# A gated recurrent block with two feed-forward parts on eight Trainium2 cores: ten row tiles transposed by TensorE, row loads queued behind stores, a gate product moved within its step, and the second layer norm in two VectorE passes

## The chip, the cores and the metric

The kernel runs on all 8 cores of one Trainium2 chip. Each core takes one of the eight batch entries, a matrix of 4096 rows and 1024 columns in float32, and holds all weights itself; the cores exchange nothing. The metric is the time on the device of the slowest core, in microseconds (us). TensorE does matrix products, VectorE and ScalarE the work on tiles, GpSimd small arithmetic and its own DMA queue, SyncE only issues DMAs.

## What is computed

The reference, cut to what matters. The gate biases, linear biases and layer-norm vectors are inputs too, and the kernel honours them.

```python
x = x + ln(A(ln(x)))            # ln without gain and shift, along the 1024 columns
x = x + ln(F(ln(x)))

def A(x):                       # per batch entry
    h = ln(x) * g1 + b1
    v, o = h @ Wv + bv, sigmoid(h @ Wo + bo)
    log_f, log_i = logsigmoid(h @ Wf + bf), logsigmoid(h @ Wi + bi)      # one per row
    c = cumsum(log_f)
    scores = exp(log_i_row + c_col - c_row, causal)
    scores = scores / (sum(scores) + 1e-6)
    x = x + o * (scores @ v)
    m = leaky_relu((ln(x) * g2 + b2) @ W1 + b1c) ** 2                    # 3072 columns
    return x + m @ W2 + b2a

def F(x):                       # W1c, W2c: sums of 32 chosen low-rank products out of 256
    return gelu(x @ W1c) @ W2c                                            # 4096 columns
```


## The kernel before, in words

Each engine runs its own program, written out by hand, and the engines meet at semaphores. Tiles are 128 rows by 1024 columns; there are 32 of them (`NT`). The stages follow each other:

**Start.** SyncE (from L302) loads constants, row tiles and the weights Wv and Wo in 8 chunks each, in the order of the list `START` (L247). `x3` means: load row tile 3 (SyncE), its statistics (VectorE), its normed rows in bfloat16 and its own normed copy in place (`rows_of_h` on ScalarE, L1075). `v` and `o` are weight chunks: VectorE adds them into a bias row (`chunk`, L795), ScalarE scales them into bfloat16 (`scale_w`, L1083). `t` is the transpose of a tile of normed rows by the DMA engines (`cols_of_h`, L264), issued by SyncE, which waits there for ScalarE. Between them lies the choice of the 32 low-rank pairs (`topk_...`), whose sums TensorE makes in banks psD and psB.

**The attention loop**, 32 steps k. The causal scores factor into row and column terms, so a step needs only its own tile and a running state. TensorE (L668 to L690): `num(k)` is the product with the scores inside the tile, `state(k)` the tile's share of the state, both in psC; `proj_v(k+1)` and `proj_o(k+1)` are 16 matmuls each, in psA and psB; every fourth step has the gates of the next four tiles (`gate_z` at its end, `gate_cols` and `gate_bc` in the following step, in psE). From step 5 one or two `compose` of 16 matmuls each build the weight W1c of the last stage, in psD; 47 of 64 stand in the loop. VectorE (L950 to L996): adds bias (`evac_o`), adds state (`ab`), statistics of tile k+7 (`AHEAD` = 7), product with the output gate, state update (`s_S`), the residual sum that ends the step (L989), then `evac_v`. ScalarE: tanh, the copies of `compose` results (`evac`, L1116) into two staging tiles `wst` that are stored to memory, the exponentials of the gates, `rows_of_h(k+7)`. GpSimd: the reciprocal roots (`rstd`), the gathers of low-rank factors (`gather_a`, L421, and `gather_b`, L431), casts of W1 and W2 through memory. `gather_a` fills one of two buffers `sga`, which ScalarE scales (`scale_a`) at the head of steps 1, 2, 5 and 6.

SyncE's queue in a step is the part that the change is about:

```python
            for k in range(NT):
                if k + 8 < NT:
                    load_x(k + 8)
                if k + AHEAD < NT:
                    cols_of_h(k + AHEAD)
                ...
                e.wait_ge(s_xb, k + 1)
                e.dma_start(xb_d[k * 128:(k + 1) * 128, :], xs[k % XR]).then_inc(s_xst[k % XR], 16)
```

There are nine row buffers (`XR`), so tile k+8 takes the buffer that the store of step k-1 reads. Queue entries are issued in order: whatever waits holds all behind it.

**The tail**: the last 17 `compose`, while W1 and W2 come in and the second norm of the first four tiles is made. GpSimd gathers the last block's factors behind compositions 48 to 51, and only then makes the four rstd of the second norm.

**The first feed-forward**, 8 groups g of four tiles. `up(g)` (L694): 24 column blocks of 8 matmuls over 512 rows, into four banks; ScalarE copies each into one of four tiles `prel`, VectorE applies the leaky pass (L1048) and squares the odd blocks (L1053), ScalarE the even ones, in order. `down(u)` (L706): 48 matmuls a tile; its first tile of a group follows the squares block by block. In `up(g)` the second norm of the next group is made: statistics (VectorE, `stats_h2`, L997), scale and shift by mean and root (ScalarE, L1166), times gain (GpSimd, `scale_h2`, L442), plus shift (VectorE, `shift_h2`, L1009), transpose by DMA.

**The second composition** (W2c) and **the second feed-forward** follow, from some 1387 us and 1616 us on core 6.

## Time and profile before

| what | us |
|---|---|
| median of 3 runs | 2509.03 (2504.34 to 2510.81) |
| the profiled execution, its own time | 2514.05 |
| its span on the slowest core (core 6) | 2512.5 |
| spans of the other cores | 2469.2 to 2496.8 |
| TensorE busy with matmuls, core 6 | 2322.6 (92%) |
| VectorE busy | 966.8 (38%) |
| ScalarE busy | 748.0 (30%) |
| GpSimd busy | 454.4 (18%) |

All figures but the first two are of one profiled execution. The median is over whole executions; the profiled one took 5 us more than it. Busy time overlaps between engines, and TensorE's 92% is an average: its idle time lies almost wholly in the first 800 us. In the profile PE is TensorE, DVE VectorE, ACT ScalarE, POOL GpSimd and SP SyncE; L989 is line 989 of the kernel; a release arrow names what an engine waited for.

### The profile page before, as it was taken

To read this page: it belongs to the slowest core of one execution; us is meant where nothing else is said; L and a number is where in the kernel's file an instruction comes from. 1 tells how busy PE (TensorE), PEld (TensorE's weight loads), DVE (VectorE), ACT (ScalarE), POOL (GpSimd) and SP (SyncE) were. 2 spreads that over 40 slices of the span, in tenths; PEclk is the share of its full clock that TensorE was granted. 3 is DMA by queue.
4 is the path that set the end of the run, shared out by engine and by line. 5 is a ranking of instruction groups with operands and counts; after the bars stand their busy time and mean duration, and the time that the engine had idled before them with its cause. 6 is when DMAs were issued, how large, how long until landed. Compare 5 with 4: busy or idle time off the path is not lost.

```text
span 2512.5 us, 30710 instructions; the slowest of 8 cores (2469.2 to 2512.5 us)
## 1 busy us (share of the span) xinstructions
PE 2322.6 (92%) x10772; PEld 1045.9 (42%) x10772; DVE 966.8 (38%) x1567; ACT 748.0 (30%) x1019; POOL 454.4 (18%) x494
## 2 busy tenths in 40 slices
PE   3679898879989999999999999999999999999998
PEld 2224344334334444444444444444444444444443
DVE  7656566534277777677765100001001010100101
ACT  4433333311334344334434311222121312212130
POOL 1222122101234334333432211000000000000000
PEclk8889999889999999999999999999999999999999
DMA  7789899757733443443335745311102110111101
GB/s 220 174 182 148 167 146 139 137 103 208 223 109 119 137 115 100 133 137 90 123 117 170 194 104 132 83 34 51 51 34 67 34 67 23 62 47 37 51 18 51
DMA packets 167624, 272.66 MB, mean 109 GB/s; under 512 B 108081, under 2 KB 108081, under 8 KB 164017
## 3 DMA queue, kind: packets, MB, share of 16 engines
q1 hardware_dynamic: 150578, 199.38, 28.0%
q0 software_dynamic: 12288, 62.92, 14.6%
q10 hardware_dynamic: 4608, 8.39, 1.0%
q8 instruction: 90, 1.47, 0.3%
q14 instruction: 60, 0.49, 0.1%
HBM read 224.52 MB, written 79.69 MB: 121 GB/s over the span
## 4 chain that ended last, share of the span: by engine, by line
PE 73%; DMA 13%; DVE 5%; issue 3%; ACT 2%; SPq 1%; POOL 1%; DVEq 0%; ACTq 0%; POOLq 0%
PE psC L756 9%; PE psB L767 9%; PE psA L767 9%; DMA xb_scr<-xs 6%; PE psA L717 6%; PE psB L717 6%; PE psC L702 5%; PE psD L756 4%; PE psE L756 4%; PE psC L740 4%; PE psD L621 3%; DMA xs<-x 3%; PE psE L702 2%; PE psD L702 2%; PE psE L740 2%
## 5 line engine op out<-in xcount | busy, mean ns | idle before, releaser
L776 DVE BATCH_NORM_STATS2 st<-psA 128x6 f32<-128x512 f32 x16 | 11.2, 699 | 780.0 <-PE psA L767 780.0
L621 PE MATMUL psD<-blk,resw 128*128 128x512 bf16 x848 | 210.4, 406 | 36.8 <-ACT wst L1121 36.8
L756 PE MATMUL psC<-xnT,w1c_b 128*128 128x512 bf16 x1024 | 231.5, 379 | 1.2 <-ACT w2c_b L1225 1.2
L417 POOL TENSOR_TENSOR mva<-mva,powc 128x1 f32<-128x1 f32 x64 | 45.7, 713 | 1025.3 <-DVE mva L793 1025.3
L767 PE MATMUL psA<-w2c_b,gT 128*128 128x512 bf16 x1024 | 223.6, 379 | 0.0
L767 PE MATMUL psB<-w2c_b,gT 128*128 128x512 bf16 x1024 | 223.6, 379 | 0.0
L1048 DVE SCALAR_TENSOR_TENSOR prel<-prel 128x512 f32<-128x512 f32 x192 | 182.1, 964 | 76.1 <-ACT prel L1202 76.1
L702 PE MATMUL psC<-h2T,w1a_b 128*128 128x512 bf16 x768 | 182.1, 392 | 17.3 <-ACT prel L1202 16.0
L717 PE MATMUL psA<-w2a_b,mT 128*128 128x512 bf16 x768 | 171.5, 382 | 9.9 <-ACT mT L1207 5.6
L717 PE MATMUL psB<-w2a_b,mT 128*128 128x512 bf16 x768 | 168.4, 379 | 0.0
L756 PEld LDWEIGHTS psC<-xnT,w1c_b 128*128 128x128 bf16 x1024 | 100.1, 98 | 122.3 <-issue 1.7
L767 PEld LDWEIGHTS psA<-w2c_b,gT 128*128 128x128 bf16 x1024 | 100.3, 98 | 120.7
L767 PEld LDWEIGHTS psB<-w2c_b,gT 128*128 128x128 bf16 x1024 | 100.0, 98 | 121.0
L621 PEld LDWEIGHTS psD<-blk,resw 128*128 128x128 bf16 x848 | 87.5, 104 | 150.8 <-issue 64.3
L546 PE MATMUL psA<-wv_b,hT 128*128 128x512 bf16 x512 | 121.5, 392 | 20.5 <-DMA hT<-hrow 20.5
L1242 ACT ACTIVATE gT<-psC 128x512 bf16<-128x512 f32 x128 | 76.3, 597 | 211.9 <-PE psC L756 211.9
L702 PEld LDWEIGHTS psC<-h2T,w1a_b 128*128 128x128 bf16 x768 | 76.4, 100 | 116.4 <-issue 33.4
L546 PE MATMUL psB<-wo_b,hT 128*128 128x512 bf16 x512 | 122.3, 394 | 0.0
L756 PE MATMUL psD<-xnT,w1c_b 128*128 128x512 bf16 x512 | 121.0, 379 | 0.0
L756 PE MATMUL psE<-xnT,w1c_b 128*128 128x512 bf16 x512 | 120.9, 379 | 0.0
L740 PE MATMUL psC<-resw,blkb 128*128 128x512 bf16 x512 | 114.6, 382 | 4.9 <-DMA blkb<-a2t,idxu 3.0
L717 PEld LDWEIGHTS psA<-w2a_b,mT 128*128 128x128 bf16 x768 | 74.9, 98 | 104.0 <-issue 17.2
(168 smaller groups left out, 2854.9 us busy)
## 6 DMA issues: line engine op xcount, KB each, us to landing
xs<-x SPq DMA_DIRECT2D x32, 512.0 KB, 5.3
xb_scr<-xs SPq DMA_DIRECT2D x32, 512.0 KB, 8.4
xa<-xb_scr SPq DMA_DIRECT2D x32, 512.0 KB, 4.1
xr<-xb_scr SPq DMA_DIRECT2D x32, 512.0 KB, 3.8
xo<-x SPq DMA_DIRECT2D x32, 512.0 KB, 4.2
x_scr<-yb SPq DMA_DIRECT2D x32, 512.0 KB, 5.1
x1r<-x_scr SPq DMA_DIRECT2D x32, 512.0 KB, 4.1
out<-fo SPq DMA_DIRECT2D x32, 512.0 KB, 2.8
```

The source lines that it names most:

```text
L417: e.tensor_tensor(m[:, 3:4], m[:, 2:3], powc[:, 0:1], op=ALU.pow).then_inc(*po.up())
L546: mm = e.matmul(ps[:, n * 512:(n + 1) * 512], hT[t % HT][:, c * 128:(c + 1) * 128], w[:, c * 1024 + n * 512:c * 1024 + (n + 1) * 512], sta ...
L621: mm = e.matmul(cbank(j), resw[:, (i // 4) * 8192 + q * 512 + (i % 4) * 128:(i // 4) * 8192 + q * 512 + (i % 4 + 1) * 128], blk[n % 2][:, ...
L702: mm = e.matmul(fcb[j % 4], w1a_b[:, c * HA + fb * 128:c * HA + (fb + 1) * 128], h2T[g % 2][:, c * 512:(c + 1) * 512], start=(c == 0), sto ...
L717: mm = e.matmul(psAB[u % 2][:, n * 512:(n + 1) * 512], mT[:, fb * 512 + i * 128:fb * 512 + (i + 1) * 128], w2a_b[:, fb * 1024 + n * 512:fb ...
L740: mm = e.matmul(fcb[j % 4], blk2[n % 2][:, q * 512 + (fb % 4) * 128:q * 512 + (fb % 4 + 1) * 128], resw2[:, h * 8192 + q * 512:h * 8192 + ...
L756: mm = e.matmul(fcb[j % 4], w1c_b[:, o:o + 128], xnT[g % 2][:, c * 512:(c + 1) * 512], start=(c == 0), stop=(c == 7))
L767: mm = e.matmul(psAB[u % 2][:, n * 512:(n + 1) * 512], gT[:, fb * 512 + i * 128:fb * 512 + (i + 1) * 128], w2c_b[:, fb * 1024 + n * 512:fb ...
L776: v.bn_stats(st[p][:, 0:6], src[:, 0:512]).then_inc(*dv.up())
L1048: v.scalar_tensor_tensor(pr, pr, 0.01, pr, op0=ALU.mult, op1=ALU.max).then_inc(s_lk, 1)
L1242: a.activation(gT[:, fb * 512:(fb + 1) * 512], fcb[i % 4], AF.Gelu_apprx_tanh).then_inc(s_ge, 1)
```

## The change

It has these parts.

- Tiles 0 to 9 are transposed by TensorE (`to_cols`): 8 blocks of 128 by 128 against an identity, into psD (tiles 0 to 4, before the loop) or psC (tiles 5 to 9, in steps 0 to 4, between proj_v and proj_o, after a wait on the state update). ScalarE copies the result out (`take_cols`). In steps 1 to 5 `num` waits for that copy. SyncE's transposes begin with tile 10.
- `AHEAD` and the number of transposed tiles `HT` fall from 7 to 6; the 2 KB that this frees is a third staging tile `wst`.
- SyncE: the row load of tile k+8 stands behind the store of step k. Tiles 6, 7 and 8 are loaded ahead of the loop, with no wait for the choice of pairs. Tiles 4 and 5 are handled between the Wo chunks.
- The sums of the choice of pairs move from psD to psB; the second bias product now comes ahead of `proj_o(0)`.
- `gate_cols` stands after `compose` and `state` of its step, not ahead of them.
- `gather_a` goes out in steps 0, 2, 4 and 6 (before 0, 1, 4, 5), `scale_a` at the end of steps 1, 3, 5 and 6; the second block's four gathers all stand in step 7.
- The second norm: `center_h2` on VectorE subtracts the mean and multiplies by the gain, `shift_h2` multiplies by the root and adds the shift. ScalarE's pass and GpSimd's product go. GpSimd makes the first four roots ahead of the last block's gathers.
- The second composition's last four gathers stand together, one tile earlier for two of them.

The diff, cut to its core:

```diff
-AHEAD = 7
-HT = 7
+AHEAD = 6
+HT = 6
+TP = 10
...
-    wst = [arena(f"wst{p}", 1024, BF16, 198.0625 + 2 * p) for p in range(2)]
+    wst = [arena(f"wst{p}", 1024, BF16, (198.0625, 200.0625, 154)[p]) for p in range(3)]
...
-    START = ["x0", "v0", "v1", "v2", "v3", "x1", "v4", "v5", "v6", "v7", "x2", "x3", "o0", "t0", "o1", "t1",
-             "o2", "o3", "t2", "o4", "t3", "o5", "o6", "o7", "x4", "x5", "x6", "t4", "t5", "t6"]
+    START = ["x0", "v0", "v1", "v2", "v3", "x1", "v4", "v5", "v6", "v7", "x2", "x3", "o0", "o1", "x4",
+             "o2", "o3", "x5", "o4", "o5", "o6", "o7"]
...
-            load_x(7)
+            for t in (6, 7, 8):
+                load_x(t)
             for k in range(NT):
-                if k + 8 < NT:
-                    load_x(k + 8)
-                if k + AHEAD < NT:
+                if TP <= k + AHEAD < NT:
                     cols_of_h(k + AHEAD)
...
                 e.wait_ge(s_xb, k + 1)
                 e.dma_start(xb_d[k * 128:(k + 1) * 128, :], xs[k % XR]).then_inc(s_xst[k % XR], 16)
+                if k >= 1 and k + 8 < NT:
+                    load_x(k + 8)
...
-            def scale_h2(u):
-                e.wait_ge(s_h2x, u + 1)
-                e.tensor_tensor(xa[u % 3], xa[u % 3], g2bc, op=ALU.mult).then_inc(s_h2g, 1)
...
-                if k in (0, 1, 4, 5):
-                    q = (0, 2, 0, 0, 4, 6)[k]
+                if k in (0, 2, 4, 6):
+                    q = k
                     gather_a(q)
                     gather_a(q + 1)
...
+            for u in range(4):
+                rstd1(mv2[u % 2], s_var2, u + 1, s_rs2)
             for j in range(max(NLOOP, 48), 52):
                 gather_after(j)
-            e.wait_ge(s_g2, 32)
-            for u in range(4):
-                rstd1(mv2[u % 2], s_var2, u + 1, s_rs2)
-                scale_h2(u)
...
+            def to_cols(t, ps):
+                e.wait_ge(s_h, t + 1)
+                if t >= 1:
+                    e.wait_ge(s_te, t)
+                for c in range(8):
+                    tr = e.transpose(ps[:, c * 128:(c + 1) * 128], hrow[t % 3][:, c * 128:(c + 1) * 128], idb)
+                tr.then_inc(s_tm, 1)
...
+                if 1 <= k and k + 4 < TP:
+                    e.wait_ge(s_te, min(k + 5, NT))
...
                 num(k)
-                if k % 4 == 3 and k + 1 < NT:
-                    gate_cols((k + 1) // 4)
                 if j < COMP0[k + 1]:
                     compose(j)
                     j += 1
                 if k + 1 < NT:
                     state(k)
                     if k % 4 == 3:
+                        gate_cols((k + 1) // 4)
                         gate_bc((k + 1) // 4, 0)
                     proj_v(k + 1)
+                    if k + 5 < TP:
+                        e.wait_ge(s_S, k + 1)
+                        to_cols(k + 5, psCt)
...
+            def center_h2(u):
+                v.scalar_tensor_tensor(xa[u % 3], xa[u % 3], mv2[u % 2][:, 0:1], g2bc, op0=ALU.subtract,
+                                       op1=ALU.mult).then_inc(s_h2x, 1)
...
-                v.tensor_tensor(h2row[u % 2], xa[u % 3], bb2bc, op=ALU.add).then_inc(s_h2, 1)
+                v.scalar_tensor_tensor(h2row[u % 2], xa[u % 3], mv2[u % 2][:, 3:4], bb2bc, op0=ALU.mult,
+                                       op1=ALU.add).then_inc(s_h2, 1)
...
-                    if fb in (10, 15, 20) and g + 1 < NG:
-                        shift_h2(4 * (g + 1) + fb // 5 - 2)
+                    if fb % 5 == 0 and fb and g + 1 < NG:
+                        center_h2(4 * (g + 1) + fb // 5 - 1)
+                    if fb % 5 == 2 and fb >= 7 and g + 1 < NG:
+                        shift_h2(4 * (g + 1) + fb // 5 - 1)
...
+            def take_cols(t, ps):
+                a.wait_ge(s_tm, t + 1)
+                if t >= HT:
+                    a.wait_ge(s_o, t - HT + 1)
+                a.activation(hT[t % HT], ps, AF.Copy).then_inc(s_te, 1)
...
-                if k in (1, 2, 5, 6):
-                    q = (0, 0, 2, 0, 0, 4, 6)[k]
-                    scale_a(q)
-                    scale_a(q + 1)
...
+                if k + 5 < TP:
+                    take_cols(k + 5, psCt)
...
+                if k in (1, 3, 5, 6):
+                    q = (0, 0, 0, 2, 0, 4, 6)[k]
+                    scale_a(q)
+                    scale_a(q + 1)
...
-            def rows_of_h2(u):
-                a.wait_ge(s_rs2, u + 1)
-                m = mv2[u % 2]
-                a.activation(xa[u % 3], xa[u % 3], AF.Identity, bias=m[:, 4:5], scale=m[:, 3:4]).then_inc(s_h2x, 1)
```

## Rows read from the trace of the kernel before

**Rows 1.** The head of the page: span of the slowest core, and of the others.

```profile
span 2512.5 us, 30710 instructions; the slowest of 8 cores (2469.2 to 2512.5 us)
```

**Rows 2.** Windows, core 6: busy (xinstructions) of PE, PEld, DVE, ACT, POOL; clock, DMA share, GB/s.

```profile
85.00:200.00 115.00, 77.58 (x368) 33.68 (x367) 62.89 (x115) 45.46 (x45) 28.17 (x27) 0.84 0.90 191
1616.00:2512.00 896.00, 884.21 (x4096) 400.71 (x4096) 92.28 (x160) 191.83 (x289) 26.01 (x64) 1.00 0.14 45
```

**Rows 3.** The chain that ended last, core 6, near 425 us: start, length, what.

```profile
425.06 27.13 DMA xb_scr<-xs
...
452.25 5.11 DMA xs<-x
```

**Rows 4.** Waits, core 6, 66 to 700 us: total, times, longest.

```profile
DVE st L776 <- DMA xs<-x: 70.2, 11, 14.6
...
ACT wst L1121 <- DMA w1c_scr<-wst: 43.0, 4, 25.3
...
PE psD L621 <- ACT wst L1121: 36.8, 5, 15.5
...
PE psE L584 <- DVE lg L828: 21.1, 7, 3.1
```

**Rows 5.** L989, cores 6 and 2 whole, core 3 five steps: min/median/max ns, first to last.

```profile
L989 DVE SCALAR_TENSOR_TENSOR xs<-ab,dn,xs x32: 1275/1277/1283, 79.2 to 611.7; 128x1024 f32<-128x1024 f32 x32
...
L989 DVE SCALAR_TENSOR_TENSOR xs<-ab,dn,xs x32: 1274/1278/1283, 79.8 to 565.1; 128x1024 f32<-128x1024 f32 x32
...
L989 DVE SCALAR_TENSOR_TENSOR xs<-ab,dn,xs x5: 1273/1276/1279, 349.2 to 411.4; 128x1024 f32<-128x1024 f32 x5
```

**Rows 6.** Windows of two up phases, core 6, columns as in rows 2.

```profile
862.50:909.50 47.00, 43.63 (x194) 19.06 (x193) 38.25 (x57) 25.95 (x38) 20.39 (x16) 0.96 0.30 93
1304.30:1345.90 41.60, 41.60 (x194) 18.86 (x193) 30.44 (x44) 24.90 (x37) 8.79 (x8) 1.00 0.21 67
```

**Rows 7.** Tile xa, core 6, one up phase: ns min/median/max.

```profile
L1169 ACT ACTIVATE xa<-xa,mva x4: 1225/1228/1242, 880.5 to 913.4; 128x1024 f32<-128x1024 f32 x4
...
L444 POOL TENSOR_TENSOR xa<-xa,g2bc x4: 2351/2358/2365, 881.9 to 914.7; 128x1024 f32<-128x1024 f32 x4
...
L1009 DVE TENSOR_TENSOR h2row<-xa,bb2bc x4: 1218/1218/1221, 889.5 to 919.0; 128x1024 bf16<-128x1024 f32 x4
```

**Rows 8.** Timeline of PE, core 6, steps 2 and 3: start, length.

```profile
100.53 0.99 PE L569 MATMUL psE<-wpr,hT 128*128 128x2 bf16 x32
101.38 3.61 PE L546 MATMUL psB<-wo_b,hT 128*128 128x512 bf16 x16
```

**Rows 9.** Window of one early step, core 6, columns as in rows 2.

```profile
79.24:89.39 10.15, 5.88 (x16) 1.99 (x17) 9.43 (x16) 3.34 (x3) 4.74 (x4) 0.66 0.68 163
```

**Rows 10.** Landing of hT transposes (L268), then of sga gathers (L428), core 6.

```profile
DMA to landing us min/median/max: 2.8/8.8/32.8
...
DMA to landing us min/median/max: 7.5/9.5/20.4
```

**Rows 11.** L432, last block's gathers, core 5: issue, then landing.

```profile
L432 POOL DMA_INDIRECT blk<-b1t,idxu x4: 943/943/946, 578.1 to 588.5; - x4
...
DMA to landing us min/median/max: 12.9/15.4/15.9
```

**Rows 12.** Timeline, core 6: POOL at 881.88, DVE at 882.42 and 918.41.

```profile
881.88 2.36 POOL L444 TENSOR_TENSOR xa<-xa,g2bc 128x1024 f32<-128x1024 f32 x1 [2.87 <-ACT xa L1169]
...
882.42 2.38 DVE L1048 SCALAR_TENSOR_TENSOR prel<-prel 128x512 f32<-128x512 f32 x1 [1.01 <-ACT prel L1202]
...
918.41 0.69 DVE L1053 TENSOR_TENSOR mT<-prel 128x512 bf16<-128x512 f32 x1 [0.17 <-DVE prel L1048]
```

**Rows 13.** Groups by line in the two up phases; the last row is the second.

```profile
L1048 DVE SCALAR_TENSOR_TENSOR prel<-prel 128x512 f32<-128x512 f32 x20 | 19.2, 971 | 5.3 <-ACT prel L1202 5.3
...
L417 POOL TENSOR_TENSOR mva<-mva,powc 128x1 f32<-128x1 f32 x3 | 2.8, 935 | 7.9 <-DVE mva L793 7.9
...
L1048 DVE SCALAR_TENSOR_TENSOR prel<-prel 128x512 f32<-128x512 f32 x23 | 15.6, 690 | 8.1 <-ACT prel L1202 8.1
```

More of the change, by code:

```diff
@@ L520, in _ @@
                     u = 4 * g + i
-                    if g == NG - 1 and i in (1, 2):
-                        gather_b2(2 * i + 2)
-                        gather_b2(2 * i + 3)
+                    if g == NG - 1 and i == 1:
+                        for q in range(4, 8):
+                            gather_b2(q)
                     if i < 3:
```

137 lines of the change are left out of this document (76 added, 61 removed).

## The prediction

> **What bounds the kernel now.** I read the page's head first. The slowest core spans 2512.5 us and the fastest 2469.2 [rows 1], and the metric is the slowest, so I follow core 6. Then the long stretches. The last one, from 1616 us to the end, is 4096 matmuls in 884.2 busy of 896 us: 0.216 us each, nothing idle, and the change does not touch it. In the first row of the same view the matmul engine is busy 77.6 of 115 us, at a mean granted clock of 0.84, while the DMA engines are 90% busy [rows 2]. So whatever can be had lies in the attention loop and in what stands around it.
>
> The chain there alternates between storing a finished row tile and loading the next: 27.13 us of xb_scr<-xs, followed at once by 5.11 us of xs<-x [rows 3]. This is the queue order of SyncE: load_x(k+8) waits until the store of step k-1 has landed, and it stands ahead of the transpose and of the store of step k. Its cost shows as VectorE waiting 70.2 us for row loads in the loop; beside it stand 43.0 us of ScalarE waiting for a w1c store, behind which the matmul engine waits 36.8 us for the staging tile, and 21.1 us of it waiting in seven places for the log gates [rows 4]. The loop's 31 steps (L989 to L989) take 532.5 us on core 6 and 485.3 on core 2; four steps with no transfer late take 62.2 us, 15.55 each, on core 3 [rows 5]. The loop is therefore limited by matmuls when transfers are on time, and by transfers otherwise.
>
> The third place is the feed-forward stage. Its up phase takes 47.0 us where the second layer norm of the next group is worked beside it, and 41.6 where it is not [rows 6].
>
> **The parts of the change, on core 6.**
>
> *Prologue.* The change takes seven transposes off SyncE, adds five transposes with five ScalarE copies, and puts tiles 4 and 5 between the weight chunks. ScalarE now waits for their statistics before it scales o2 and o4. Tile 6's statistics only move, from the prologue to step 0. Five copies of some 1.2 us, the price of a 128x1024 pass on ScalarE [rows 7], and the later bias product make the first output projection some 4 us later. In step 0 one of the eleven waits for a row load goes, as tiles 6 to 8 are now loaded early. Sum: 0, from -5 to +5.
>
> *The transposes.* Eight 128x128 blocks per tile. No row has one. A matmul of 2 columns beside a 128-column weight paces at 0.99/32 = 0.03 us and one of 512 columns at 3.61/16 = 0.226 [rows 8]; a 128-column one lies between, so a tile costs 0.25 to 1.8 us, and I take 0.6, near the quarter of the wide one. In steps 0 to 4 they stand between proj_v and proj_o behind a new wait on the state update (s_S), and num waits for the copy. One step between is VectorE-bound: 9.43 us busy of 10.15 [rows 9]. Matmul path: evac_o and acc 2.5, state 0.4, proj_v 3.5, wait for the state some 1.3, transposes 0.6, proj_o 3.5: 11.8, so 12 us. Step 2 adds 2.5, as gate_z(1) waits for tile 7's copy; the gates of step 3 add 2. Five steps: 65 us, 13 each, where core 6's mean step is 532.5/31 = 17.2 [rows 5].
>
> *Loads and stores.* load_x(k+8) now stands behind the store of step k. The need: store plus load must fit in two steps and 5 us, 36 us, where before they had one step and 5 us, 20. The chain's worst pair is 32.2 [rows 3]. So the 70.2 us of waits nearly vanish; what is late next is the gather or the transposed tile, whose lead falls from seven steps to six. A transposed tile is needed one step, some 16 us, after issue; landing is 8.8 in the median and 32.8 at most [rows 10], so one or two of six gate groups wait a few us.
>
> *Three staging tiles.* The store has two steps to land, not one: most of the 36.8 us goes, but it overlaps with the loads' time in the same steps.
>
> *Gate product later.* gate_cols stood ahead of the composing matmuls and held them for the log gates, 3.0 us a time. Now 16 matmuls and the state run first. Against it stands some 0.6 us in gate_bc(1), which waits for em. Seven times 2.4: 17 us.
>
> *Gathers and scalings.* scale_a now ends the step, and the last two gathers of fc1_A go out in step 6, while their scaling also stands in step 6 and holds tanh(7) on ScalarE and compose(4). They land in 7.5 to 20.4 us [rows 10]. Cover is under 10 us; the price is 10, between 0 and 18.
>
> Loop: 65 for the first five steps, then 26 steps at 15.55 are 404, less 17, plus 10, plus 15 for transfers that are late all the same on the slowest core (a third of the 50 by which its loop exceeds 31 undisturbed steps, 482). That is 477; I take 480. **-52**, bounds -17 (the gates alone) and -75 (no transfer late).
>
> *Tail of 17 compositions.* GpSimd now does the four second-norm rstd before the last block's four gathers. These went out from 578.1 to 588.5 on core 5 and landed in 12.9 to 15.9 us [rows 11]. rstd(3) waits for a reload of xa that comes behind the first shift and the big weight loads, so the gathers go out some 8 us later, and compose(56) waits. ScalarE is free of the norm rows, which gives 5 us back. Sum **+3**, from -8 to +12.
>
> *Second norm in the feed-forward.* Removed per tile: ScalarE's pass of 1.23 us, GpSimd's product of 2.36. Added: VectorE's centring pass, with two tile inputs, at the price of its STT over 1024 columns, 1.28 us [rows 5]; the add of 1.22 becomes one of the same size [rows 7]. On its face VectorE, which sets this phase, gets more work. But the leaky pass of 0.69 us takes 2.38 when it starts inside GpSimd's product: it ends with that product [rows 12]. Over an up phase it averages 971 ns against 690 without the norm [rows 13]. So each product costs VectorE 1.69 us, and it waits about 0.93 us a time for ScalarE behind the norm pass (1.01 in the row shown [rows 12], part of the 5.3 of the phase [rows 13]). The last square starts at 918.4, 55.9 after the phase's begin, 56.6 with its length; the down product, which without a stall starts after 41.4, needs it 46 matmuls, 9.9 us, later. The difference, 5.3, is the lost 5.4. After: -4*1.69 -4*0.93 +4*1.17 (issue pace), +1.1 for the last shift, now ahead of the last square: -4.7. Take 4.3 a group, seven groups: **-30**, from 0 to -38.
>
> Three leaky passes, a square and the centring, some 4 us, stand between the statistics and the shift, and GpSimd's two rstd steps take 0.94 us each [rows 13]; one hold of 1.28 more still fits. The Trainium skill, SBUF — State Buffer, section "Who interferes with whom", says a VectorE instruction with two SBUF inputs and a GpSimd one that reads SBUF exclude each other for the whole instruction, the first one winning. By that rule the new passes hold GpSimd's rstd steps back in turn, where the row above leaves it open whether GpSimd ever waits.
>
> *End.* The second composition's gathers go out earlier: 0, -4 at best.
>
> **Sum:** 0 -52 +3 -30 = -79. The profiled execution took 2514.05 us (span 2512.5 and 1.5 around it), 5 above the median of 2509.0. 2514-79 = **2435 us**.
>
> **Rivals.**
> (A) *The DMA engines are the bound.* For: 0.90 busy. Against: at core 2 the same work goes through in 47 us less. Then a removed wait comes back as a late gather or transpose; the loop gains its 17 and little more: 2470. Chance 0.20.
> (B) *The up phase does not gain*, because VectorE's added passes eat what the freed lock gives: 2465. For: sum of work nearly level. Against: the square's arithmetic. 0.17.
> (C) *No transfer late even on the slowest core*, loop at 455: 2410. 0.12.
> (D) *Cold clock.* Steps 0 to 4 have gaps; the first shown has a granted clock of 0.66 [rows 9], between the two levels, 1.2 and 2.4 GHz. If the added transposes leave it at 1.2, both projections take 3.5 us more each, for five steps: +35, 2470. 0.06. The Trainium skill, TensorE: Matmul & The Clock Gate, section "Part 4: PE-mode transpose", says transposes do not count as busy for that clock, and gives some 275 to 390 ns each; by its price a tile would be 2.2 to 3.1 us. No row shows either.
> (E) *Slower.* Place: VectorE in the up phases. If the stretching of the leaky pass is not GpSimd's doing, each of 28 tiles costs 1.28 more, and the shift behind a late rstd another 0.5; +44 to +50 in place of -30 is 2514, and with the loop at 490, 2524. It decides once a tile costs VectorE over (52-3)/28 = 1.75 us more than before. Against: start and end of the 2.38 fit to 0.1 us. 0.03.
> The forecast itself: 0.40; none of it, no change, 0.02.
>
> **How the numbers follow.** Of the terms the loop can be off by 20, the up phases by 15 up or 8 down, tail and prologue by 10. The forecast's own range is 2415 to 2460. With (A), (B), (D) and (C) it is 2402 to 2480. A change of under 0.3% is what a measurement of this kernel cannot tell. Faster 0.95, same 0.02, slower 0.03.
>
> **What would show it.** After: VectorE's waits for xs<-x in the loop under 20 us; no wait for lg at gate_cols; 31 steps in 465 to 495 us; a wait at compose(4) or tanh(7) of some 10 us; leaky passes of 0.69 us and up phases of 41.5 to 44 us; a stall ahead of compose(56). The prediction is wrong if xb_scr<-xs still leads the chain, if steps 0 to 4 take over 75 us, or if up phases stay at 47.

## The result, and the profile after

The changed kernel takes 2475.34 us in the median of four runs (2472.73 to 2477.06), the kernel before 2509.92 beside it (2504.34 to 2513.3): a ratio of 0.9863, 95% interval 0.9842 to 0.9885. The gain is 34.6 us, where 79 was forecast. All ratios here leave out those executions in which the cores of one or both dies showed a lower granted clock and took longer. Two parts of the change, the second norm and the later gate product, shorten their stages in the profile about as forecast. The new order of row loads with its shorter lead also gained, but it brought a wait with it at the end of the loop that took a large part of that gain back.

The page of the changed kernel, its slowest core (core 2): span, chain by engine, and the group of the leaky pass (busy us, mean ns | idle before). The chain of the kernel before stands behind it, by engine. Of its 13% for DMA, 6% were stores of finished row tiles (xb_scr<-xs) and 3% row loads (xs<-x); in the changed kernel the loads have 2%, and the stores are not among its costliest lines.

```profile
span 2475.4 us, 30592 instructions; the slowest of 8 cores (2427.2 to 2475.4 us)
...
PE 80%; DVE 6%; DMA 4%; issue 4%; ACT 2%; another core or an unknown queue 2%; POOL 1%; SPq 0%; DVEq 0%; ACTq 0%; POOLq 0%
...
L1082 DVE SCALAR_TENSOR_TENSOR prel<-prel 128x512 f32<-128x512 f32 x192 | 136.7, 726 | 71.3 <-ACT prel L1237 71.3
```

```profile
PE 73%; DMA 13%; DVE 5%; issue 3%; ACT 2%; SPq 1%; POOL 1%; DVEq 0%; ACTq 0%; POOLq 0%
```

The line that finishes a row tile, L989 before, is L1017 now. Its 32 executions on core 2:

```profile
L1017 DVE SCALAR_TENSOR_TENSOR xs<-ab,dn,xs x32: 1274/1278/1283, 80.2 to 592.2; 128x1024 f32<-128x1024 f32 x32
```

So the loop's 31 steps take 512.0 us, 20.5 less than the 532.5 of [rows 5]. The slowest cores stand against each other like this (before core 6, after core 2): start of the loop +1.0, loop -20.5, from tile 31 to the first up matmul 66.8 to 77.0 (+10.2), from there to the second composition 708.6 to 680.0 (-28.6), second composition +0.9, the last stage 0. The sum is -37, as the spans say.

These are two single cores. In the mean of the eight, the loop goes from 503.2 to 491.7, and the change is uneven over its steps (by the starts of L989 and L1017, mean of eight cores, us):

| steps | before | changed |
|---|---|---|
| 0 to 5 | 74.9 | 66.9 |
| 5 to 7 | 40.1 | 43.0 |
| 7 to 26 | 310.6 | 286.7 |
| 26 to 27 | 23.6 | 41.8 |
| 27 to 31 | 54.0 | 53.3 |

So some 33 us are gained and 21 are lost again, 18 of them in the one step from 26 to 27.

The waits from 66 to 700 us on core 2, for comparison with [rows 4]:

```profile
PE psE L584 <- DMA hT<-hrow: 42.7, 1, 42.7
PE psD L640 <- DMA blk<-b1t,idxu: 18.3, 2, 14.7
PE psD L640 <- ACT resw L1129: 12.7, 1, 12.7
ACT resw L1129 <- DMA sga<-a1t,idxu: 12.5, 4, 5.0
DVE st L803 <- DMA xs<-x: 11.8, 5, 5.3
```

The 70.2 us of row loads have become 11.8, and the waits of the matmul engine for the log gates (21.1) and for the staging tile (36.8) are under 2 us. But at the head stands one wait of 42.7 us that was not there: gate_z(7), at L584, for transposed columns. The timeline there:

```profile
481.75 0.78 PE L584 MATMUL psE<-wpr,hT 128*128 128x2 bf16 x24
525.19 0.36 PE L584 MATMUL psE<-wpr,hT 128*128 128x2 bf16 x8 [42.66 <-DMA hT<-hrow]
```

Of 32 gate matmuls 24 run, for tiles 28 to 30; the last eight wait for tile 31. Who fills the queues at its issue, in the timeline of all engines:

```profile
463.45 0.61 POOL L453 DMA_DIRECT2D w2b_scr<-w2a  x1
...
464.37 1.35 POOL L446 DMA_INDIRECT blk<-b1t,idxu  x1 [0.30 <-issue]
...
464.85 1.23 SPq L283 DMA_TRANSPOSE hT<-hrow  x1
465.73 1.09 POOL L453 DMA_DIRECT2D w2b_scr<-w2a  x2
466.18 7.11 SPq L346 DMA_DIRECT2D xb_scr<-xs  x1
```

GpSimd issues one cast of 512 KB a step. What holds it to its step is the rstd of the row norm ahead of it in the queue, and in some steps a gather. With the last rstd, in step 25, nothing holds it: the casts of steps 26 to 28 go out with that of step 25 (two of them begin inside this window, the last one right behind it). The lines of the transpose (L283) and of the casts (L453) from 460 to 470 us give the time to landing:

```profile
DMA to landing us min/median/max: 60.2/60.2/60.2
...
DMA to landing us min/median/max: 22.2/37.7/63.6
```

On the other cores the same transpose lands after 21.7 to 51.7 us, and the wait at gate_z(7) is 4.1 to 34.1. How full the DMA engines are shows in windows (columns as in rows 2), core 2, first of the kernel before, then of the changed one:

```profile
240.00:480.00 240.00, 226.20 (x1130) 105.00 (x1151) 152.48 (x274) 81.46 (x113) 52.09 (x60) 0.96 0.90 155
```

```profile
240.00:480.00 240.00, 231.60 (x1188) 108.83 (x1211) 162.71 (x290) 87.34 (x120) 55.24 (x63) 0.99 0.98 162
480.00:520.00 40.00, 2.53 (x33) 1.47 (x31) 0.00 (x0) 0.60 (x1) 0.00 (x0) 0.56 1.14 63
```

The DMA share rises from 0.90 to 0.98: the same transfers in less time. In the last row the matmul engine stands still while the DMA engines are busy throughout (share 1.14, though they move only 63 GB/s). Over the eight cores the share from 240 to 480 us is 0.81 to 0.93 before and 0.89 to 1.01 after. The Trainium skill, DMA: Bandwidth & Descriptors, section "Issuing engines are not separate DMA queues", says that transfers of GpSimd and SyncE run on the same 16 DMA engines and interleave there; the trace agrees: SyncE's transpose of 60.2 us lands among GpSimd's casts of 22.2 to 63.6.

In the tail, the timeline of GpSimd and of the matmul engine on core 2:

```profile
617.67 1.45 POOL L431 TENSOR_TENSOR mva<-mva,powc 128x1 f32<-128x1 f32 x1 [12.46 <-DVE mva L820]
619.29 0.75 POOL L433 TENSOR_SCALAR mva<-mva 128x1 f32<-128x1 f32 x1 [0.17 <-POOL mva L431]
620.19 1.03 POOL L446 DMA_INDIRECT blk<-b1t,idxu  x1 [0.15 <-PE psA L640]
```

```profile
616.48 7.07 PE L640 MATMUL psA<-blk,resw 128*128 128x512 bf16 x32
638.27 1.01 PE L640 MATMUL psD<-blk,resw 128*128 128x512 bf16 x2 [14.72 <-DMA blk<-b1t,idxu]
```

The last block's gathers stand behind the fourth rstd of the second norm, whose statistics come 12.46 us late, and compose(56) then waits 14.72 us for them. The up phases are what was forecast. First a window of one with the norm beside it, in the changed kernel (core 2, columns as in rows 2), then the leaky pass from 720 to 1300 us, close to seven groups, before and after, core 2:

```profile
844.70:887.50 42.80, 41.67 (x190) 18.57 (x192) 37.33 (x61) 22.91 (x35) 13.34 (x13) 1.00 0.41 111
```

```profile
L1048 DVE SCALAR_TENSOR_TENSOR prel<-prel 128x512 f32<-128x512 f32 x167 | 156.3, 952 | 46.3 <-ACT prel L1202 46.3
```

```profile
L1082 DVE SCALAR_TENSOR_TENSOR prel<-prel 128x512 f32<-128x512 f32 x162 | 112.1, 706 | 14.9 <-ACT prel L1237 14.9
```

### The profile page after: what moved, and what is told of

It is laid out like the page before. It is cut to its first block, busy times and chain, and to the rows that moved or that the text cites. A ratio compares the mean times of both kernels' runs of the same rounds, so it can differ in the third digit from the quotient of the medians.

```text
span 2475.4 us, 30592 instructions; the slowest of 8 cores (2427.2 to 2475.4 us)
## 1 busy us (share of the span) xinstructions
PE 2289.3 (92%) x10637; PEld 1045.9 (42%) x10852; DVE 956.3 (39%) x1600; ACT 722.4 (29%) x997; POOL 376.9 (15%) x462
## 4 chain that ended last, share of the span: by engine, by line
PE 80%; DVE 6%; DMA 4%; issue 4%; ACT 2%; another core or an unknown queue 2%; POOL 1%; SPq 0%; DVEq 0%; ACTq 0%; POOLq 0%
PE psC L783 9%; PE psB L794 9%; PE psA L794 9%; PE psD L640 6%; PE psB L744 6%; PE psA L744 6%; PE psE L783 4%; PE psD L783 4%; PE psB L553 4%; PE psC L767 4%; PE psC L729 4%; PE psA L553 3%; PE psD L729 2%; PE psE L729 2%; DMA xs<-x 2%
## 5 line engine op out<-in xcount | busy, mean ns | idle before, releaser
L640 PE MATMUL psD<-blk,resw 128*128 128x512 bf16 x836 | 195.9, 386 | 33.3 <-DMA blk<-b1t,idxu 18.3
L729 PE MATMUL psC<-h2T,w1a_b 128*128 128x512 bf16 x752 | 172.7, 379 | 2.6 <-ACT wst L1159 1.3
L1082 DVE SCALAR_TENSOR_TENSOR prel<-prel 128x512 f32<-128x512 f32 x192 | 136.7, 726 | 71.3 <-ACT prel L1237 71.3
L640 PEld LDWEIGHTS psD<-blk,resw 128*128 128x128 bf16 x848 | 83.8, 99 | 137.8 <-issue 41.8
L553 PE MATMUL psB<-wo_b,hT 128*128 128x512 bf16 x500 | 116.4, 386 | 1.0 <-issue 0.2
## 6 DMA issues: line engine op xcount, KB each, us to landing
xs<-x SPq DMA_DIRECT2D x32, 512.0 KB, 12.9
xb_scr<-xs SPq DMA_DIRECT2D x32, 512.0 KB, 8.8
xa<-xb_scr SPq DMA_DIRECT2D x32, 512.0 KB, 4.3
xr<-xb_scr SPq DMA_DIRECT2D x32, 512.0 KB, 4.0
xo<-x SPq DMA_DIRECT2D x32, 512.0 KB, 4.1
x_scr<-yb SPq DMA_DIRECT2D x32, 512.0 KB, 4.8
x1r<-x_scr SPq DMA_DIRECT2D x32, 512.0 KB, 4.1
out<-fo SPq DMA_DIRECT2D x32, 512.0 KB, 2.8
```

The costliest lines, as they stand in the source:

```text
L553: mm = e.matmul(ps[:, n * 512:(n + 1) * 512], hT[t % HT][:, c * 128:(c + 1) * 128], w[:, c * 1024 + n * 512:c * 1024 + (n + 1) * 512], sta ...
L640: mm = e.matmul(cbank(j), resw[:, (i // 4) * 8192 + q * 512 + (i % 4) * 128:(i // 4) * 8192 + q * 512 + (i % 4 + 1) * 128], blk[n % 2][:, ...
L729: mm = e.matmul(fcb[j % 4], w1a_b[:, c * HA + fb * 128:c * HA + (fb + 1) * 128], h2T[g % 2][:, c * 512:(c + 1) * 512], start=(c == 0), sto ...
L1082: v.scalar_tensor_tensor(pr, pr, 0.01, pr, op0=ALU.mult, op1=ALU.max).then_inc(s_lk, 1)
```

## The experiments

For every kernel the table gives the ratio of its runs to those of the kernel before, measured beside it, with the 95% interval. The columns behind it are means over the eight cores of its profiled execution, in us: the loop's 31 steps (first to last start of the line that finishes a tile), VectorE's waits for rows in it, the matmul engine's waits at gate_z for transposed columns, the stretch from tile 31 to the first up matmul, and from there to the second composition (FFN1). A difference of some 12 us between two loops can be chance: before and b_norm have the same loop code and show 503.2 and 491.9, while changed, a_tail, a_read and a_write, with the changed kernel's loop, show 487.2 to 498.9. Steps 7 to 26 are clear of that: 310.6 and 302.8 in the first two, 281.4 to 289.9 in these four.

| kernel | ratio (interval) | loop | rows | columns | tail | FFN1 |
|---|---|---|---|---|---|---|
| before | 1 | 503.2 | 46.7 | 0.7 | 67.5 | 708.8 |
| changed | 0.9863 (0.9842-0.9885) | 491.7 | 17.8 | 22.6 | 77.6 | 679.9 |
| a_pace | 0.9841 (0.9763-0.9919) | 485.1 | 13.1 | 18.4 | 78.2 | 680.2 |
| a_tail | 0.9806 (0.9758-0.9853) | 489.6 | 19.7 | 23.8 | 65.0 | 679.9 |
| a_gather | 0.9869 (0.9822-0.9916) | 497.2 | 20.8 | 25.2 | 77.5 | 680.2 |
| a_late | 0.9795 (0.9765-0.9825) | 463.1 | 14.0 | 1.1 | 86.1 | 680.1 |
| a_late_tail | 0.9714 (0.9686-0.9741) | 461.1 | 9.8 | 0.5 | 71.0 | 680.0 |
| a_late8_tail | 0.9796 (0.9753-0.9839) | 460.9 | 10.0 | 0 | 83.4 | 680.0 |
| a_read | 1.0057 (1.0028-1.0085) | 498.9 | 23.0 | 24.4 | 75.8 | 719.2 |
| a_write | two runs, 2461.9 and 2467.1 us, no interval | 487.2 | 10.7 | 22.8 | 77.0 | 680.3 |
| b_load6 | 1.0001 (0.9973-1.003) | 506.4 | 6.7 | 25.6 | 67.6 | 708.8 |
| b_order7 | 1.044 (1.0399-1.0481) | 601.2 | 199.3 | 8.0 | 67.5 | 708.7 |
| b_gate | 0.9969 (0.9941-0.9997) | 484.4 | 47.3 | 0 | 67.3 | 709.2 |
| b_norm | 0.9853 (0.9811-0.9894) | 491.9 | 29.5 | 0 | 65.8 | 679.5 |
| b_norm_gate | 0.9822 (0.9776-0.9869) | 487.2 | 54.6 | 0 | 65.6 | 679.5 |
| b_ng_late | 0.9858 (0.9824-0.9892) | 479.3 | 52.8 | 0 | 71.3 | 679.5 |
| b_all7 | 1.0314 (1.0259-1.037) | 585.8 | 196.1 | 0 | 73.2 | 679.2 |

Kernels a_ are the changed one with an edit, kernels b_ the one before with an edit. By that measure the changed kernel's loop as a whole, 491.7, is not told from the loop before; those of a_late (463.1) and b_order7 (601.2) are.

**The casts, paced (a_pace).** On the changed kernel:

```diff
                 if 5 <= k < 29:
+                    if k + AHEAD >= NT:
+                        e.wait_ge(s_xb, k)
                     cast(k - 5)
```

> The changed kernel, with GpSimd's casts of steps 25 to 28 each held back until its own step's tile is done (the wait is on constants, the work is the same). Burst theory: the last transposes wait because four casts of 512 KB go out together with the issue of tile 31's transpose. Then tile 31's columns land within about 20 us of their issue (after: 22 to 60), TensorE's wait at gate_z(7) falls from 12 to 43 us to 0 to 5 on most cores, step 26 to 27 from 25 to 62 us to 18 to 25, and the kernel takes 20 to 35 us less than the changed one: about 2445 us. Rival, shorter lead alone (or the row loads): the transpose lands as late without the burst, the wait stays at 12 us or more on most cores, and the time is within 5 us of 2475. Second rival, the casts only move: they land in later steps, and the tail's first loads (of casts' rows, compose 56) wait for them, so gate_z(7) is quick but less than 10 us are kept.

The wait at gate_z(7) became more even, 11.8 to 25.0 us on every core where it was 4.1 to 42.7, but it did not go, and the time is not told from the changed kernel's. The edit also held less than I wrote: with s_xb at k the casts of steps 25 and 26 still went out together, and only those of 27 and 28 came later. Tile 31's transpose on core 4 still lands late (its line L283, 461 to 470 us):

```profile
DMA to landing us min/median/max: 42.5/42.5/42.5
```

With two of the four casts held back the longest wait on any core is 25.0 us, where the five kernels with the changed kernel's loads and the full burst (changed, a_tail, a_gather, a_read, a_write) have 32.3 to 42.7; but the mean of 18.4 is near the changed kernel's 22.6. The first theory was too narrow: two casts beside the transpose are enough for most of the wait, and this run cannot say how much is their coming at once and how much their load.

**The square roots behind the gathers (a_tail).**

```diff
             for j in range(NLOOP, 48):
                 gather_after(j)
-            for u in range(4):
-                rstd1(mv2[u % 2], s_var2, u + 1, s_rs2)
             for j in range(max(NLOOP, 48), 52):
                 gather_after(j)
+            for u in range(4):
+                rstd1(mv2[u % 2], s_var2, u + 1, s_rs2)
```

> The changed kernel, with GpSimd's four square roots of the second norm moved from ahead of the last four block gathers to behind them. If the wait of compose(56) for its block (about 15 us on every core) comes from these four waits ahead of the gathers, it falls to under 3 us, the stretch from tile 31 to the first up matmul from 77 to 81 us to about 67, and the kernel takes about 10 us less. Rival: the gathers are late because the DMA queues are full, or the norm's start becomes the bound: the stretch keeps its 77 us or more, and no time is saved.

It held for the tail. compose(56) waits 0.7 to 5.6 us for its block, where under 3 was expected and 14.5 to 18.6 were spent. GpSimd's timeline on core 4 shows the last block's gathers going out at the matmul engine's pace, before the square roots:

```profile
599.75 0.94 POOL L446 DMA_INDIRECT blk<-b1t,idxu  x1 [29.04 <-PE psA L640]
...
610.12 0.94 POOL L446 DMA_INDIRECT blk<-b1t,idxu  x1 [2.51 <-PE psA L640]
611.08 0.59 POOL L431 TENSOR_TENSOR mva<-mva,powc 128x1 f32<-128x1 f32 x1
```

The tail goes from 77.6 to 65.0, shorter on every core. The ratio falls by 0.0057, some 14 us, which fits, though the two intervals still touch.

**The gathers' old steps (a_gather).**

```diff
-                if k in (0, 2, 4, 6):
-                    q = k
+                if k in (0, 1, 4, 5):
+                    q = (0, 2, 0, 0, 4, 6)[k]
...
-                if k == 7:
+                if k in (6, 7):
...
+                if k in (1, 2, 5, 6):
+                    q = (0, 0, 2, 0, 0, 4, 6)[k]
+                    scale_a(q)
+                    scale_a(q + 1)
```

> The changed kernel, with the gathers of the first compositions, their scalings and the second group of gathers back at the steps at which the kernel before has them (gathers in steps 0, 1, 4, 5, scalings ahead of steps 1, 2, 5, 6, second gathers in steps 6 and 7). If step 6 to 7 (24 to 27 us) is long because the scalings wait for gathers issued one step before, it goes to 18 to 20 us, and 5 to 7 us are saved, the gate of step 1 being no longer than now. Rival: the time is only handed on; the first five steps grow by as much (over 70 us), or step 7 to 8 does, and the time is within 2 us of the changed kernel's.

The rival was right. Step 6 to 7 falls from 25.2 us in the mean to 17.8, but steps 5 to 7 together only from 43.0 to 41.5, and the first five steps grow from 66.9 to 71.1. The wait that the change made at compose(4) was paid for by what it took out elsewhere, and the time (0.9869) is not told from the changed kernel's.

**Loads behind stores with a lead of six, on the kernel before (b_load6).**

```diff
-AHEAD = 7
-HT = 7
+AHEAD = 6
+HT = 6
...
-            load_x(7)
+            for t in (6, 7, 8):
+                load_x(t)
             for k in range(NT):
-                if k + 8 < NT:
-                    load_x(k + 8)
...
                 e.dma_start(xb_d[k * 128:(k + 1) * 128, :], xs[k % XR]).then_inc(s_xst[k % XR], 16)
+                if k >= 1 and k + 8 < NT:
+                    load_x(k + 8)
```

> The kernel before, with the row loads a step behind the stores and rows 6 to 8 loaded ahead of the loop, as in the change, and the lead of norm and transpose cut from seven steps to six; all transposes still by DMA with two staging tiles, gate and second norm as before. If the shorter lead is what lets the burst of casts be seen, VectorE's waits for rows fall from 30 to 70 us to 5 to 30 on each core, but a wait for the columns of tile 31 or of another group of four (10 to 45 us a core) appears, so the time is within 10 us of the kernel before. Rival, the lead has no part in it: load waits fall, no column wait over 10 us appears, and it takes 20 to 40 us less.

The first theory held, and this is the most telling run: the row waits fall from 46.7 to 6.7, the columns' waits rise from 0.7 to 25.6, and the time is the same, 1.0001. It also bears on a part that no kernel here has by itself, the transposes on the matmul engine. b_load6 has none of them, and its steps 0 to 5 take 64.3 us in the mean, against 74.9 before and 66.9 in the changed kernel; a_gather, which has them together with b_load6's gathers and lead, takes 71.1. So the first steps became shorter by the new order of loads, and nothing here shows that the transposes on the matmul engine help. On b_load6's slowest core (core 0):

```profile
PE psE L567 <- DMA hT<-hrow: 35.3, 2, 30.4
...
DVE st L774 <- DMA xs<-x: 14.4, 5, 10.2
```

**The last four casts behind the loop's gathers (a_late).**

```diff
-                if 5 <= k < 29:
+                if 5 <= k < 25:
                     cast(k - 5)
...
+            for n in range(20, 24):
+                cast(n)
             for j in range(NLOOP, 48):
                 gather_after(j)
```

> The changed kernel, with the last four casts of the second weight matrix (512 KB each) issued by GpSimd behind its last gather of the loop, about step 29, in place of steps 25 to 28. Theory, by now: the DMA engines are the bound of the loop's second half (share 0.89 to 1.01 from 240 to 480 us on the changed kernel's cores, 0.81 to 0.93 before the change), and what they are behind with is paid at gate_z(7), where the last columns are needed a step earlier than before. Four casts are some 25 to 30 us of all 16 engines. So the wait at gate_z(7) falls from 4 to 43 us to 0 to 8 on each core, step 26 to 27 from 25 to 62 us to 18 to 26, and the kernel takes 15 to 25 us less than the changed one, the tail and the first down phase staying within 3 us. Rival, lead alone: the transpose takes its 20 to 40 us whatever else is in the queues, and the wait stays above 10 us on most cores.

The wait at gate_z(7) is gone on six cores and 1.3 to 1.5 us on the other two; step 26 to 27 takes 17.7 to 19.4 us on every core. The loop falls by 28.6 us in the mean, the time by 0.0068, some 17 us. The tail was expected to stay and did not: it grew by 8.5, since compose(56) waits 21 to 27 us for a block that now comes behind both the square roots and the casts. In the window that had 2.53 us of matmuls the engine is busy throughout (core 2):

```profile
480.00:520.00 40.00, 39.80 (x190) 18.36 (x193) 24.50 (x36) 7.38 (x15) 5.86 (x8) 1.00 0.75 171
```

**Both (a_late_tail), and eight casts (a_late8_tail).** The edits of a_late and a_tail; in the second, the casts of steps 21 to 28 come behind the gathers of the loop.

> The last four casts issued about step 29 and the square roots of the second norm behind the last gathers, together. If the two are separate waits on one path, the sum of their gains shows: 25 to 40 us less than the changed kernel, near 2440 us, with TensorE's wait at gate_z(7) under 8 us and the stretch from tile 31 to the first up matmul at 61 to 68 us. Rival: the casts now stand ahead of the last blocks' gathers in GpSimd's queue and in the DMA engines, so the block of compose(56) is late again, the stretch stays at 75 us or more, and only one of the two gains is left.

> As a_late_tail, with eight casts in place of four issued about step 29. If the load waits of steps 17 to 24 too come from the DMA engines' load (VectorE still waits 0 to 26 us a core for rows in a_late_tail), they shrink in the steps without casts (21 to 24) and 0 to 8 us more are saved: 2421 to 2430 us. Rival: eight casts are some 55 us of all DMA engines in a tail of 70 us that has its own gathers and weight loads, so the wait of compose(56) and the first down phase (49 to 50 us) grow, and it takes 5 to 25 us more than a_late_tail.

The two gains add up: 0.9714, a median of 2429.4 us, the best version here. Against the changed kernel's ratio it is 0.0149 lower, some 37 us; the tail at 71.0 is 3 above its expectation. With eight casts nothing more is had in the loop, and the tail pays 12.4: the second rival.

**The parts alone, on the kernel before (b_norm, b_gate, b_norm_gate).** Two cuts of the second norm's lines, and then the gate's; as in the change, b_norm also drops ScalarE's pass and GpSimd's product and adds the centring pass.

```diff
-                v.wait_ge(s_h2g, u + 1)
+                v.wait_ge(s_rs2, u + 1)
...
-                v.tensor_tensor(h2row[u % 2], xa[u % 3], bb2bc, op=ALU.add).then_inc(s_h2, 1)
+                v.scalar_tensor_tensor(h2row[u % 2], xa[u % 3], mv2[u % 2][:, 3:4], bb2bc, op0=ALU.mult,
+                                       op1=ALU.add).then_inc(s_h2, 1)
```

```diff
-                if k % 4 == 3 and k + 1 < NT:
-                    gate_cols((k + 1) // 4)
...
+                        gate_cols((k + 1) // 4)
```

> The kernel before, with the second layer norm alone done as in the change: two VectorE passes, none by ScalarE and none by GpSimd. If the up phases of 47 us were long because of the norm's GpSimd product beside VectorE's leaky passes, and the two VectorE passes fit, FFN1 (first up matmul to the third product) goes from 708.6 to 680 us on every core, up phases 41.4 to 43, and the kernel takes 25 to 32 us less: ratio about 0.988 to 0.99. The loop stays as before. Rival: part of that gain in the change came from the earlier end of the loop or from another part, and FFN1 stays above 690 us.

> The kernel before, with the gate's product alone moved to its later place in the step. By the engines' own times TensorE's waits for the logits (21 us on a core) go and each of seven gate steps is 2.3 us shorter: 16 us less, ratio about 0.994. Rival, the DMA bound: the loop's second half is paced by the DMA engines (share 0.81 to 0.93), so what the gate gives is taken back by waits for rows and columns, and the kernel takes 0 to 6 us less, ratio 0.998 to 1.

> The kernel before with the two parts that shortened engine work on the path: second norm in two VectorE passes, and the gate's product later. The rest of the change (ten tiles transposed by TensorE, lead of six, loads behind the stores, gathers a step earlier and later) is left away. If the parts add up as measured alone (0.985 and 0.997), the time is about 0.982 of the kernel before, 2455 to 2465 us, which is 10 to 20 us less than the whole change takes: the rest of the change then costs more than it brings. Rival: the two want the same room, or the rest of the change is worth something by itself, and the time is 2475 us or more.

The norm alone makes FFN1 679.5 and the ratio 0.9853, as much as the whole change. The gate's 0.9969, some 8 us, lies between theory and rival; of the waits for the log gates one is left on each core, 2.5 to 4.6 us, and the row waits are unchanged (47.3). Both together give 0.9822, the sum of the two. The intervals of this one and of the whole change overlap, so it is likely but not shown that the rest of the change costs something; with the two errors taken together, it brings some 3 us at most.

**Idle work on GpSimd (a_read, a_write).** In groups 1 to 6, behind each square root of the second norm:

```diff
+                        if g >= 1:
+                            for _ in range(2):
+                                e.tensor_tensor(tlf, b2bc[:, 0:512], b2bc[:, 512:1024], op=ALU.mult).then_inc(*po.up())
+                                e.wait_ge(*po.now())
```

```diff
+                        if g >= 1:
+                            for _ in range(4):
+                                e.memset(tlf, 0.0).then_inc(*po.up())
+                                e.wait_ge(*po.now())
```

> The changed kernel with idle work added on GpSimd, as much as the norm's product that the change took away there: in groups 1 to 6 of FFN1, behind the square root of each second norm, two two-input products of 128x512 into a scratch tile (outputs as before). Port theory: what stretched VectorE's two-input leaky passes before was GpSimd reading two operands beside them. Then passes of 1.5 us and more appear again and the mean of L1082's successor goes from 706 towards 950 ns, the up phases of groups 1 to 6 from 42.8 to 45 to 47, and FFN1 takes 680 plus 12 to 28 us. Rival, order of work: the phases were long because VectorE waited for GpSimd's product in the norm's chain; work that nobody waits for then costs under 3 us, and the passes stay at about 706 ns.

> The changed kernel with idle work added on GpSimd that only writes: at the same places as in a_read, four fills of a 128x512 scratch tile (outputs as before). Port theory, after the Trainium skill's page SBUF — State Buffer, section Who interferes with whom: GpSimd's reads contend with VectorE's, its writes alone don't. Then the leaky passes stay at 700 to 730 ns and FFN1 at 680 to 683 us. Rival: any work of GpSimd beside VectorE's two-input passes stretches them, and FFN1 grows as in a_read.

Groups of core 2 from 720 to 1300 us, six groups of a_read and then seven of a_write:

```profile
L1086 DVE SCALAR_TENSOR_TENSOR prel<-prel 128x512 f32<-128x512 f32 x144 | 138.3, 975 | 9.4 <-ACT prel L1241 9.4
L518 POOL TENSOR_TENSOR tlf<-b2bc 128x512 f32<-128x512 f32 x48 | 78.7, 1639 | 3.4
```

```profile
L1086 DVE SCALAR_TENSOR_TENSOR prel<-prel 128x512 f32<-128x512 f32 x168 | 116.2, 705 | 18.6 <-ACT prel L1241 18.6
L518 POOL MEMSET tlf<- 128x512 f32 x96 | 50.2, 523 | 8.8 <-POOL tlf L518 0.4
```

Nobody waits for the products, and yet FFN1 grows by 39.3 us, above the range of 12 to 28. The stretched passes alone make that up: 144 of them at 975 ns in place of 706 are 38.7 us more. Nor is it a late square root behind the products in GpSimd's queue: for these roots GpSimd itself waits 108.3 us for VectorE's statistics in the same window. The fills, 50.2 us of them beside the same passes, change nothing. One place in a_read shows it in the timeline:

```profile
873.33 3.90 POOL L518 TENSOR_TENSOR tlf<-b2bc 128x512 f32<-128x512 f32 x2
874.36 3.42 DVE L1086 SCALAR_TENSOR_TENSOR prel<-prel 128x512 f32<-128x512 f32 x2
```

Two passes that take 0.69 us each by themselves take 3.42, and two products, of which the shortest of all 48 took 1.26, take 3.90: each engine is held by the other. The Trainium skill, SBUF — State Buffer, section "Who interferes with whom", says that a VectorE instruction with two SBUF inputs contends with a GpSimd instruction that reads SBUF, and not with one that only writes it. Both runs agree: 975 ns a pass beside the products, 705 beside the fills.

**Lead or order (b_order7), and the rest of the change (b_ng_late, b_all7).** b_order7 is b_load6's order of loads with AHEAD and HT at 7, rows 7 and 8 ahead of the loop. b_ng_late is b_norm_gate with a_late's edit. b_all7 has both.

> The kernel before with the row loads behind the stores (rows 7 and 8 ahead of the loop), lead seven and all else kept. If the shorter lead is what exposes the last columns, gate_z(7) waits under 6 us on every core here (13.7 to 30.4 with the lead of six), while VectorE's waits for rows fall from 27 to 70 us a core to 5 to 35, and 5 to 25 us are saved. Rival: loads that run ahead are what crowds the columns out, then gate_z(7) waits 10 us or more here too, and the time stays within 5 us of the kernel before.

> The kernel before with the second norm in two VectorE passes, the gate's product later and the last four casts about step 29. With a lead of seven nothing waits for the last columns, so taking the four casts out of steps 25 to 28 brings 0 to 8 us against b_norm_gate (2460): 2450 to 2460 us. Rival: the DMA engines' load itself is the bound; then 15 us or more are saved as in the changed kernel, down to 2445 or less.

> b_ng_late with the row loads behind the stores as in b_order7: everything but TensorE's transposes, the lead of six, the gathers' new steps. If the transposes by TensorE bring what the first five steps show (66 to 69 us against 72 to 80) it takes 5 to 15 us more than a_late_tail (2429): 2434 to 2450. Rival: they bring nothing that the end keeps, and it takes 2430 us or less.

b_order7 answered another question than the one it was built for. It is 4.4% slower; on its slowest core (core 5):

```profile
DVE st L777 <- DMA xs<-x: 208.7, 24, 23.8
```

With a lead of seven the statistics of row k+8 are due in the very next step after a load that now goes out behind the store of step k; 24 steps wait. Lead six is not a loss beside the new order of loads, it is its condition. The columns' wait fell to 8.0 us in the mean (1.0 to 14.5), but not below 6 as expected, in a kernel whose steps are stretched anyway; whether lead seven alone would hide the burst under the new order stays open. The kernels with the old order and a lead of seven (before, b_gate, b_norm, b_norm_gate) wait 0 to 5.7 us there. Their tile 31 is issued two steps ahead of its use, and their casts of steps 26 to 28, which go out together as well, leave 9 to 11 us behind it on every core, so these kernels do not separate the lead from the casts.

b_ng_late came out as its first theory had it: no gain over b_norm_gate (0.9858 and 0.9822, overlapping). It differs from a_late_tail by the transposes on the matmul engine, the new order with its lead, the third staging tile and the gathers' steps, and a_late_tail is 0.0144 lower, 36 us. So that part of the change is worth having once the casts are out of its way; which of its pieces brings it is not shown, and the one kernel that would tell, a_late_tail with all transposes on the DMA engines, is missing. b_all7 was expected at 2434 to 2450 us and took over 2550: with the order but not the lead, it says nothing more than b_order7.

## Why the prediction was right or wrong

*Loop, -52: wrong, and this is the step that failed.* Measured -20.5 on the slowest cores and -11.5 in the mean of the eight, which is about what two loops of the same code differ by. Most of its terms come out near: the first five steps take 65.8 to 69.4 us where 65 was given, though for a path through the added transposes, while b_load6 without them takes 64.3; eight transposes take 0.61 us, 0.6 forecast; undisturbed gate steps fall from 20.1 to 17.8, 2.3 for 2.4, of which the end keeps about half where the part stands alone (b_gate, some 8 us for 17); step 6 to 7 takes 7 more than an undisturbed one where 10 was given; VectorE's row waits fall to 4.0 to 36.3 us a core (forecast: under 20; mean 17.8). What failed is the sentence on the shorter lead, "so one or two of six gate groups wait a few us". I took the median landing, 8.8 us, and the worst, 32.8 [rows 10], as if they fell on any tile by chance. The one that is waited for longest is the same tile on every core: tile 31, issued with GpSimd's unpaced casts and, since the lead is shorter, needed one step after its issue and not two. It costs 4.1 to 42.7 us, and taking the casts away from it (a_late) takes the wait away. And by clearing the row waits the change packed the same transfers denser (share 0.90 to 0.98 on core 2), so that tile landed in 60.2 us, against 32.8 at most in [rows 10]. Fifteen us stood in the sum for late transfers of all kinds; they were 42.7 on the slowest core for this one alone.

*Rival A, the DMA engines, 2470 us at 0.20,* came nearest in time and half in mechanism. It said that a removed wait comes back as a late transpose. b_load6 is that (loop 503.2 and 506.4). Whether the engines are a bound or only late at one deadline a_late alone cannot say: its loop fell by 28.6 us, about the 25 to 30 that four casts were put at. The rival says that the same casts would be worth as much elsewhere, and they are not: with the old order and a lead of seven their move takes 8 us from the loop (b_norm_gate 487.2, b_ng_late 479.3), and the time does not fall. So what counted is which transfer stood beside which deadline.

*Tail, +3: too small.* The delay was foreseen, its length not: 8 us were given, and the last of the four gathers goes out 31.9 us behind tile 31 (core 2) where it was 18.3 (core 6), 13.5 later. The 5 us credited for ScalarE's freedom did not show, as the path went through the gathers. Measured +10.2; the bound was 12. a_tail confirms the mechanism.

*Second norm, -30: right,* -28.6, with leaky passes at 706 ns (690 forecast) and up phases of 41.4 and 42.8 (41.5 to 44). a_read and a_write confirm the cause, b_norm the size. Rivals B and E fall with it. *Cold clock, D:* falls; the first two steps take the 12.0 us given, and the granted clock over the first five is 0.93 (core 2), where it was 0.84 before (core 6). *Prologue 0:* +1.0. *C,* no transfer late, 2410: not met, but with the two edits of a_late_tail the loop takes 461 us, close to its 455.

What was expected and seen: no log-gate wait, the wait at compose(4) (12.7), the stall ahead of compose(56). None of the three signs named for a wrong prediction came: the stores no longer lead the chain, steps 0 to 4 stay under 75 us, the up phases are not 47. What was not foreseen, and stood in no sign but the loop's 465 to 495 us (512.0), is a wait at gate_z over a few us.

## What to carry to other kernels

Shortening a lead is not priced by the median landing of the transfer but by its worst instance, and the question to put is which other queue issues what at that moment; here a queue that nothing held back any more. After a wait is removed, look at which deadline the now denser transfers meet next. And when an engine's instruction is moved ahead of another engine's gathers in one queue, price the instruction's own wait, not its duration. A GpSimd operation that reads two tiles beside VectorE's two-input passes costs both engines time even when nobody waits for its result.

## What was not expected of the hardware

Idle two-input products on GpSimd, 78.7 us busy in six groups on core 2, lengthened FFN1 by 39.3 us, and it is then 10.4 longer than in the kernel before, whose products did as much work a tile and were waited for. A transpose by DMA of one row tile, 2.7 us at its shortest and 7.6 in the median on core 2 before, took 60.2 beside four casts of 512 KB, a gather and two stores. Eight 128x128 transposes on the matmul engine took 0.61 us in a row; the Trainium skill, TensorE: Matmul & The Clock Gate, section "Part 4: PE-mode transpose", gives 275 to 390 ns for one, and the durations of single ones here are 216 to 314, but pipelined they start some 0.055 apart (the next product starts 0.44 us after the first of eight).
